# Weight halves loaded in twos, the rows of means written between stores of sums, and four normalizations ahead of gated v

## The edit

The products P1 and P2 read one load of a whole row-1 row (A1); P7 and P6 share one load of stored sums (S32), P5 and P3 another (S14); P4 keeps its half (A22). A load of two units that would begin at the ring's last unit skips that unit. A load's units become free when its later product is done. In chunk 0 the rows of means are written after the store of sums i, 4, and read back after all stores; in the later chunks both stay together. Four normalizations instead of five stand ahead of the first gated v, all of them before the gates of 8 to 11, and the sums of xn move one gated v later.

```diff
-S_AT = {"P7": 0, "P6": 1, "P5": 2, "P3": 3}
+LOADS = {"A1": ("P1", "P2"), "S32": ("P7", "P6"), "S14": ("P5", "P3"), "A22": ("P4",)}
+LOAD_OF = {name: (part, at) for part, names in LOADS.items() for at, name in enumerate(names)}
...
+def pair_loads(pairs):
+
+    return list(dict.fromkeys((kind, m, LOAD_OF[name][0])
+                              for kind, m, name in interleaved(pairs)))
...
-        o = interleaved(PAIRS_A)
+        o = pair_loads(PAIRS_A)
...
-        o += interleaved(PAIRS_L)
+        o += pair_loads(PAIRS_L)
...
-            n, last = (1, ld) if len(ld) == 3 else (2, (*ld, 1))
+            if len(ld) == 3:
+                n = len(LOADS[ld[2]])
+                last = max(done[c, (*ld[:2], name)] for name in LOADS[ld[2]])
+            else:
+                n, last = 2, done[c, (*ld, 1)]
+            if n == 2 and len(free_at) % RING == RING - 1:
+                free_at.append(free_at[-RING])
+                summed_at.append(summed_at[-RING])
             at = len(free_at)
-            free_at += [done[c, last]] * n
+            free_at += [last] * n
...
-            weights_landed(e, c, (kind, m, name))
+            weights_landed(e, c, (kind, m, LOAD_OF[name][0]))
...
-            w = wview(c, (kind, m, name))
+            part, at = LOAD_OF[name]
+            w = wview(c, (kind, m, part))[:, at * (GEOM[MATRIX[kind]][1] // 2):]
...
-                for j in range(5):
+                for j in range(4):
                     normalize(c + 1, j)
-                    if j >= 2:
-                        gate(c, j + 6)
-                gate(c, NH - 1)
+                for j in range(8, NH):
+                    gate(c, j)
             for kind, j in TAIL:
                 if kind == "v":
                     gated(c, j)
                     if not last:
-                        if j < 3:
-                            normalize(c + 1, 5 + j)
-                        elif j < 7:
-                            sum_xn(c + 1, j - 3)
+                        if j < 4:
+                            normalize(c + 1, 4 + j)
+                        else:
+                            sum_xn(c + 1, j - 4)
                         shift_k(c + 1, j)
...
-            if name in S_AT:
-                lo = S_AT[name] * (K // 2)
-                return w_sum[nm].ap()[j * 128:(j + 1) * 128, lo:lo + K // 2]
-            row = 2 * j if name == "P4" else 2 * j + 1
-            lo = 0 if name == "P1" else K // 2
-            return w_in[nm].ap()[row * 128:(row + 1) * 128, lo:lo + K // 2]
+            if name[0] == "S":
+                lo = 0 if name == "S32" else K
+                return w_sum[nm].ap()[j * 128:(j + 1) * 128, lo:lo + K]
+            row = 2 * j if name == "A22" else 2 * j + 1
+            lo = K // 2 if name == "A22" else 0
+            return w_in[nm].ap()[row * 128:(row + 1) * 128, lo:K]
...
             for g in range(4):
                 e.dma_start(to[g], ms_t[32 * g:32 * g + 2 * NB, :]).then_inc(d_ms, 16)
+
+        def rows_back(c):
+
             e.wait_ge(d_ms, 64 * c)
             e.wait_ge(v_scan, 12 * (c - 1) + 10)
...
                     store_sums("i", m)
+                    if m == 4:
+                        rows(1)
                     store_sums("a", m)
...
-                rows(c + 1)
+                    rows(c + 1)
+                rows_back(c + 1)
```

More of the change, by code:

```diff
@@ L320, in wview @@
         lo = place[c, ld][0] * UNIT
-        return ring[:, lo:lo + (K // 2 if len(ld) == 3 else K)]
+        return ring[:, lo:lo + (K // 2 * len(LOADS[ld[2]]) if len(ld) == 3 else K)]
     def weights_landed(e, c, ld):
@@ L1181, in load_weights @@
                 e.wait_ge(v_s, sums)
-            if c == 1 and ld[-1] in S_AT:
+            if c == 1 and len(ld) == 3 and ld[2][0] == "S":
                 n = sums_at(*ld[:2])
```

## What the kernel has to compute

```python
xn = layernorm(x)                       # x: 8 x 4096 x 1024
gate, u = xn @ Wg.T, xn @ Wi.T          # 1536 wide
y  = causal_conv4(u) + conv_b
ig, rg = sigmoid(y @ lru_Wi.T + b), sigmoid(y @ lru_Wg.T + b)
alpha = exp(-8 * softplus(lam) * rg)
h  = scan(alpha, sqrt(1 - alpha**2 + 1e-6) * ig * y)      # h = alpha*h_prev + input
x  = x + (gelu(gate) * h) @ Wo.T
       + sigmoid(xr @ W_r.T) * (relu(xk @ W_k.T)**2 @ W_v.T)  # xr, xk mix xn with its shift
```

## The kernel as it stood

| what | before |
|---|---|
| time, median of 3 | 1313.49 us (1311.82 to 1314.79) |
| profiled execution: time / span | 1315.2 us / 1313.5 us |
| busy: PE, DVE, ACT, POOL | 1268.7, 901.1, 747.0, 373.8 us |
| PE waits for gated v (DVE, L755) | 16.4 us: 12.2, 1.7 and 2.6 us in chunks 0, 1, 2 |
| PE waits at the start (POOL, L1160) | 12.7 us |
| PE waits for scalar evictions (L983, L935) | 5.8 and 2.8 us |
| PE waits for weights (DMA to ring) | 3.0 and 0.4 us |
| granted clock, 225 to 310 us / 590 to 625 / 905 to 940 | 0.92 / 1.00 / 0.95 |
| software queue (q0: weights), 366 to 382 us / 382 to 400 us | 41.8% / 96.7% of the DMA engines |
| hardware queue (q1: the rest), the same | 45.6% / 4.7% |
| weight loads of 128 KB issued from 366 to 382 us | 10.0 to 11.3 us to landing (medians) |

### One profiled run, no edit

One profiled execution on the slowest core, in us unless ns is written; L12 is line 12 of the kernel. 1 busy time (PEld: TensorE's weight loads), 2 busy tenths in 40 slices (PEclk: granted clock), 3 DMA queues, 4 the chain that ended last, 5 costly groups with the idle time before them and its releaser, 6 DMA issues.

```text
span 1313.5 us, 19731 instructions; the slowest of 8 cores (1299.4 to 1313.5 us)
## 1 busy us (share of the span) xinstructions
PE 1268.7 (97%) x5856; PEld 570.8 (43%) x5856; DVE 901.1 (69%) x959; ACT 747.0 (57%) x879; POOL 373.8 (28%) x694
## 2 busy tenths in 40 slices
PE   6999999987999999999998999999999999999998
PEld 3444444443444444444443444444444444444444
DVE  4995488848548847879646864987864894587622
ACT  4758657731146778883116687887113767888400
POOL 4111001110246333421135523431114633342110
PEclk9999999998999999999999999999999999999999
DMA  8899867898788879879978869887996786777873
GB/s 204 153 183 178 170 132 150 182 183 224 171 179 161 132 158 204 186 122 202 219 180 183 144 118 213 183 181 121 227 216 145 147 136 128 147 153 124 190 154 92
DMA packets 94950, 219.24 MB, mean 167 GB/s; under 512 B 13824, under 2 KB 41472, under 8 KB 94848
## 3 DMA queue, kind: packets, MB, share of 16 engines
q0 software_dynamic: 72576, 136.10, 60.7%
q1 hardware_dynamic: 22272, 81.88, 20.2%
HBM read 274.26 MB, written 32.53 MB: 234 GB/s over the span
## 4 chain that ended last, share of the span: by engine, by line
PE 81%; DMA 6%; DVE 6%; ACT 3%; issue 3%; POOL 0%; SPq 0%; DVEq 0%; ACTq 0%; POOLq 0%
PE pb L444 45%; PE pb L508 36%; DVE tmp L738 2%; DMA xt_sb<-x 2%; ACT tmp L983 1%; DMA ring<-wg 1%; DMA ring<-wi 1%; DMA al<-ms_s 1%; ACT u L978 1%; DVE xt_sb L613 1%; DVE tmp L730 1%; DVE tmp L727 1%; DMA xa<-xt 1%; DVE gg L748 1%; DMA ms_s<-ms_t 1%
## 5 line engine op out<-in xcount | busy, mean ns | idle before, releaser
L508 PE MATMUL pb<-xa,ring 128*128 128x512 bf16 x864 | 193.3, 379 | 2.8 <-ACT pb L935 2.8
L444 PE MATMUL pb<-gg,ring 128*128 128x512 bf16 x768 | 174.0, 385 | 16.4 <-DVE pb L755 16.4
L508 PE MATMUL pb<-y,ring 128*128 128x512 bf16 x648 | 146.7, 379 | 0.0
L720 DVE SCALAR_TENSOR_TENSOR tmp<-u,cv,tmp 128x1024 f32<-128x1024 bf16 x96 | 122.9, 1280 | 24.3 <-ACT tmp L983 20.8
L508 PE MATMUL pb<-xr,ring 128*128 128x512 bf16 x576 | 134.0, 381 | 4.5 <-ACT tmp L983 4.5
L508 PEld LDWEIGHTS pb<-xa,ring 128*128 128x128 bf16 x864 | 84.2, 98 | 105.6 <-issue 4.9
L955 ACT ACTIVATE al<-xn,sc 128x1024 f32<-128x1024 bf16 x32 | 36.8, 1149 | 154.9 <-DVE xk L698 154.6
L444 PE MATMUL pb<-y,ring 128*128 128x512 bf16 x576 | 124.5, 379 | 0.0
L444 PEld LDWEIGHTS pb<-gg,ring 128*128 128x128 bf16 x768 | 76.0, 99 | 110.4 <-issue 22.8
L444 PE MATMUL pb<-ka,ring 128*128 128x512 bf16 x512 | 115.1, 379 | 0.0
L444 PE MATMUL pb<-xr,ring 128*128 128x512 bf16 x512 | 111.7, 379 | 0.0
(11 more groups left out here) (105 smaller groups left out, 1932.1 us busy)
## 6 DMA issues: line engine op xcount, KB each, us to landing
xa<-x SPq DMA_DIRECT2D x32, 512.0 KB, 11.6
out<-xa SPq DMA_DIRECT2D x31, 512.0 KB, 6.4
xt_sb<-xt SPq DMA_DIRECT2D x27, 512.0 KB, 6.6
ring<-lwg_s POOLq DMA_DIRECT2D x72, 192.0 KB, 3.6
ring<-lwi_s POOLq DMA_DIRECT2D x72, 192.0 KB, 3.8
xt_sb<-x SPq DMA_DIRECT2D x24, 512.0 KB, 8.2
ring<-wo POOLq DMA_DIRECT2D x32, 384.0 KB, 7.6
ring<-lwg POOLq DMA_DIRECT2D x54, 192.0 KB, 4.5
```

Of the source, the lines that this page charges most:

```text
L444: mm = e.matmul(psum[banks_of(kind, j)][:, h * HT:(h + 1) * HT], w[:, at * 128:(at + 1) * 128], moving(k, h), start=(at == 0 and kind != " ...
L508: mm = e.matmul(into, w[:, q * 128:(q + 1) * 128], operand(kind, name, q), start=(fresh and q == 0), stop=(q == nk - 1), skip_group_check= ...
L720: e.scalar_tensor_tensor(t, uv(j, tap, T), cv[:, 4 * j + tap:4 * j + tap + 1], t, ALU.mult, ALU.add).then_inc(v_cc, 1)
```

## Expected

TensorE was taken to bound the kernel, busy 1268.7 of 1313.5 us; 1313.5 less 18 us of gains plus 25 us of costs gave 1320 us, 8 in 10 between 1303 and 1336, slower by over 0.2% at 0.59.

## Measured

Slower: a run takes 1.1% more time than it did.

The kernel became slower: 1328.4 us (median of three runs, 1327.1 to 1330.0) against 1313.9 us, a ratio of 1.0113 with a 95% interval of 1.0092 to 1.0134, and by that ratio +14.9 us. The forecast was slower too, but by 6.5 us.

A forecast was written before the change was run, and what follows sets the result against it.

The forecast's parts named there:

- a gain of 18 us: TensorE's waits in chunks 0 to 2: shorter waits for gated v and weights, and clock regained, sum to 18 us.
- a cost of 25 us: All six stage starts: 22 us of stalls and lowered clock make 28 us, less absorbed scalar waits, 25 us.
- The main cause: Stage starts: third pair's S32 overwrites second pair's A1, free after the 11th product, needed by the 14th; 22 us of stalls.
- Where it stalls: Each stage's start, before the third pair's P7: some 4.5 us in each first stage, 3 in each second.
- later pairs hold with seven products of slack: Pairs after the third in each stage: 7 products of slack, so they should hold; no cost was counted.
- The clock after a stall: After each of the six stalls at stage starts: about 1 us of lowered clock.
- scalar waits: Small scalar waits of TensorE absorb part of the cost, bringing 28 us down to 25 us.
- The gain in chunk 0: Chunk 0's tail: rows read back 9.1 us sooner, a normalization off the path; about 11 of 12.2 us should go.
- 2 us of half clock: The 288 matmuls after chunk 0's wait took 64.4 us against 62.3 in chunk 1; 2 us should come back.
- The smaller gains: Chunks 1 and 2 give some 3 us, small waits for weights perhaps 2 us.
- The other side: Stage starts: S32 lands in 3.5 us, stalls shrink to 1 or 2 us without clock loss; 1305 us, no separate chance.

The follow-up runs named there:

- loads in twos alone: The changed kernel with the order of normalizations, gates, sums and rows put back as before, leaving only the two-unit loads: 1342.2 us, ratio 1.022.
- new order alone: The kernel before with only the new order of normalizations, gates, sums of xn and rows, loads as before: 1300.3 us, ratio 0.9894.
- rows alone: The kernel before with only chunk 1's rows of means written after the store of sums i, 4 and read back after all stores: 1306.4 us, one run.

## Afterwards

### Why the prediction had the direction and missed the size

The prediction set a gain of 18 us against a cost of 25 us and came to 1320 us, 6.5 us slower than before. Measured: 1328.4 us, 14.9 us slower (ratio 1.0113, 1.0092 to 1.0134). With the parts separated the gain was 14 us (ratio 0.9894) and the cost 29 us (ratio 1.022): both terms were mis-sized by 4 us, each in the direction that made the net too small.

**The main cause: right.** The loss came from merging the two halves of the row-1 weights into one load: a load that serves two products holds both its units until the later one. The row-1 load (for the products P1 and P2) of a stage's second pair is held until the stage's 11th product, and the third pair's load of sums overwrites it and is needed by the 14th. GpSimd's queue, which issues the weight loads in order, stood 4.02 us until the 11th product was done, issued at 372.74 us, and TensorE could go on at 378.78 us. Waits of TensorE for weights rose from 1.4 to 22.7 us (means of the cores); the forecast was 22 us. Splitting only the row-1 load again, with the loads of sums still in twos, brought the waits down to 1.3 us and the time to 1300.9 and 1306.6 us. Delaying only the third pair's first load of sums in the kernel before, at its old size, and so all behind it in the queue, cost 17.5 us (ratio 1.0133). So the lateness makes the stalls, and size alone makes none: 384 KB landed in 3.9 us where the row-1 load was split, almost as 192 KB before (3.6 us). But a late load that is also large stalls for longer, 4.4 to 4.7 us in the second stages of chunks 1 and 2 against 3.4 us for the late small one. By the Trainium skill, page "DMA: Bandwidth & Descriptors", section "Anatomy of one DMA — SWDGE (gpsimd) path", a transfer costs about 2.0 us plus its bytes at 436 GB/s, so 192 KB more would add an estimated 0.45 us; the traces agree in kind, with 0.3 us more in the medians.

**Where it stalls: partly missed.** The prediction placed one stall at each stage's start, before the third pair's P7. In the first stages of chunks 1 and 2 another stood one product earlier: the second pair's P5, the 13th product, waited 2.39 us, as its load overwrites a unit of the first pair's row-1 load, free only after the 6th. The second stages, forecast at 3 us, took 4.9 and 4.8 us in chunks 1 and 2 on core 2; the first stages, forecast at 4.5 us, took 4.2 and 3.1 us there; chunk 3 took less, 2.1 and 1.8 us at these places. The forecast had counted other traffic only at the first stages. In the second stages of chunks 1 and 2 the hardware queue took 47.6% and 48.7% of the DMA engines while the late load was in flight, and nothing in chunk 3. That later pairs hold with seven products of slack was right but for waits of 1.8, 1.0 and 0.3 us.

**The clock after a stall: a term that was too small.** One microsecond for each of six stalls was forecast. After the stalls of 4.2 and 4.9 us in chunk 1 on core 2 the next 12 and 13 matmuls took 5.28 and 5.71 us, 0.44 us each against 0.22, and 2.7 us were lost each time (44 matmuls in 12.37 us, where such a run takes 9.67; 18 in 6.79 us, where 4.05 is usual). After those of 3.1 and 4.8 us in chunk 2 and of 2.1 us in chunk 3's first stage 1.7 us were lost, after the 1.8 us of its second stage hardly anything. For the loads in twos alone the mean span grew by 26.0 us: 22.6 us of waits for weights, 3.9 us less of scalar waits (forecast: 3), 1 us less of other waits, and so about 8 us remain for slower matmuls, where 6 had been forecast; the granted clock fell from 0.994 to 0.988. By the Trainium skill, page "TensorE: Matmul & The Clock Gate", section "Wait — 56ns, not 53.3ns?", back-to-back matmuls of 512 columns start 426.7 ns apart at 1.2 GHz and 215.7 ns apart at 2.4 GHz; the traces agree, with 440 ns behind a stall and 216 ns in a long stretch (976 in 210.67 us).

**The gain in chunk 0: the step that failed.** It was forecast that about 11 of the 12.2 us before gated v would go, and 2 us of half clock with them. As a mean of the cores that wait fell only from 10.8 to 4.6 us, and to 3.5 us with the new order and the old loads, where it was 2.0 to 4.8 us on the single cores. On the same core 5 12.2 us became 6.0 us. The rows were indeed read back 8.8 us sooner there. But their read took 14.1 us to land instead of 12.3, and the fourth feature's load, issued once the first normalization was done, took 10.0 us instead of 7.6, so that VectorE waited 5.3 us for it instead of 1.7. Of the 8.8 us 4.6 were left when the fourth feature could be normalized. The four gates (4.6 us) had been moved behind that wait, where before one of them filled part of it: the sum had counted the normalization that left the path (2.5 us) and not the gate that joined it; together they gave 1.5 us. The half clock did not come back either: the 288 matmuls after the wait took 64.5 us on core 2 against 64.4 us before on core 5 (63.6 us after on that core), as a wait of 4.9 us costs the clock too. Only cores 4 and 7, whose waits had shrunk to 2.9 and 2.1 us, ran them in 62.3 us. (The clock of 0.92 on which the prediction leaned is that of 225 to 310 us, with the wait in it; over the 288 matmuls it was 0.97, and their extra 2 us were lost in the first few, 12 of them in 4.62 us.)

**The smaller gains.** In chunks 1 and 2 the waits for gated v, 2.9 us as a mean of the cores, went (forecast: 3 us). Small waits for weights, put at perhaps 2 us, gave 0.4 us with the new order alone (1.4 to 1.0).

**The other side.** The way to 1305 us was a load that lands in 3.5 us and stalls of 1 to 2 us without loss of clock. On core 2 chunk 3 came near it (3.7 and 3.6 us to landing, 2.1 and 1.8 us of wait, 1.7 us of clock lost after the first); in chunks 1 and 2 the same loads took 4.8 to 6.7 us.

What stays open: how the 14 us of the new order divide between the earlier rows and the rest (the rows alone gave 1306.4 us in a single run), how the 29 us divide between the lateness, the size of a late load and the second pair's late sums, and what interleaving the gates with the wait for the fourth feature would give; that wasn't tried.

### What to carry to other kernels

Before merging two loads, work out for each what it overwrites and which use frees it last: merging halves whose uses lie five to nine products apart shortened the lead of a later load from 13 products to 2, and the loads in twos cost 29 us though they took fewer packets and less of the DMA engines. Merge what is used close together (with the sums in twos and the row-1 load split, TensorE waited 1.3 us for weights), and leave apart what is used far apart. If a stall is found, count the slow matmuls behind it as well as the stall, and look at what else moves while the late load is in flight: the share of the DMA engines over the whole span does not tell it. When work is taken off a path, check what is put on it, and whether the next load on that path starts sooner and lands later.

### What the runs showed of the hardware

After waits of TensorE of 4.2 and 4.9 us the next 12 and 13 matmuls ran at 1.2 GHz (0.44 us each), and 2.7 us were lost; after one of 4.8 us in a later chunk 1.7 us; on core 3 a wait of 3.8 us was followed by 18 matmuls in 4.04 us, at the full 2.4 GHz; and after a wait of 1.8 us the next 9 took 2.23 us, 0.25 us each. So the length of a wait alone did not tell what it cost. The software queue's median for the same 384 KB loads of sums was 3.9 us with the row-1 load split and 6.1 us with it merged. A late load of 384 KB took 6.7 us to land while the hardware queue had 47.6% of the DMA engines, and 3.6 us where that queue moved nothing.
